# Sums of the first norm in f32 by half spans, V of the first pair beside its own attention, norms of the feed forward spread over three units

## The edit

The very first norm: TensorE sums x itself in f32, against f32 constants (`onesf`), in two halves of four chunks as each half of a span arrives; the casts on ScalarE go, the squares stay in bf16. The sums of all four spans are placed at fixed points between K0, Q0, V0 and K1. VectorE runs the four norms in a row, the variance ahead of the subtractions, and the copies of Q and of V0 go to ScalarE. V1, V2 and V3 of the first pair move into the steps of its own attention; each block of queries waits for its own V. In the feed forward a norm spreads over three units: mean sums and squares at chunk 0 and square sums and variance at chunk 5 of unit u + 1, the reciprocal root on ScalarE behind the gelus of unit u + 2, and the subtractions and multiplications in unit u + 2, one chunk beside each.

```diff
     if s == 0:
         before = []
-        names = ["K0", "Q0", "V0", "K1", "Q1", "V1", "K2", "Q2", "V2", "K3", "Q3", "NK0", "NQ0", "V3", "NX0"]
+        names = ["K0", "Q0", "V0", "K1", "Q1", "K2", "Q2", "K3", "Q3", "NK0", "NQ0", "NX0"]
         for nm in names:
...
         us = pair_units(s, p + 1)
         if s == 0 and p == 0:
-            us = us + [("RL", 0, 0, i) for i in range(8)]
+            us = [("V", 0, 0, i) for i in range(1, 4)] + us + [("RL", 0, 0, i) for i in range(8)]
         items = [(u, j) for u in us for j in range(UNIT_MM[u[0]])]
...
+SUMS_BEFORE = {
+    ("K", 0): [(k, sp, h) for sp in range(2) for h in range(2) for k in "ME"],
+    ("Q", 0): [("M", 2, 0), ("E", 2, 0), ("M", 2, 1), ("E", 2, 1), ("M", 3, 0)],
+    ("V", 0): [("E", 3, 0), ("M", 3, 1), ("E", 3, 1)],
+}
...
     railt = sb("railt", [128, 4096], BF16, O_R[1] + 22528)
-    nxc = [sb("nxc%d" % i, [128, 4096], BF16, O_R[1] + 16384 * i) for i in range(2)]
+    onesf = sb("onesf", [128, 128], F32, O_R[1])
     nsq = [sb("nsq%d" % i, [128, 4096], BF16, O_R[1] + 16384 * i + 8192) for i in range(2)]
...
     ln_done = sem("ln_done")
-    n_cast = sem("n_cast")
+    onesf_set = sem("onesf_set")
     n_sq = sem("n_sq")
...
             bi = (s * NPAIR + p) * 4 + b
             sl = slot(s, p)
-            if t == 0:
+            if s == 0 and p == 0:
+                if kt == 4 * b:
+                    wait_unit_out(pe, ("V", s, p, b))
+            elif t == 0:
                 wait_unit_out(pe, ("V", s, p, 3))
                 wait_unit_out(pe, ("V", s, p, 2))
-                if it == 0:
-                    pe.wait_ge(ones_set, 2 * (s + 1))
+            if it == 0:
+                pe.wait_ge(ones_set, 2 * (s + 1))
             if kt == 0 and bi > 0:
...
             mm.then_inc(l_mm, 1)
-        def first_sums(sp):
-            if sp >= 2:
+        def first_sums(kind, sp, h):
+            if kind == "M":
+                pe.wait_ge(x_in[2 * sp + h], 16)
+            elif sp >= 2 and h == 0:
                 pe.wait_ge(n_var, sp - 1)
-            for c in range(NCH):
-                pe.wait_ge(n_cast, NCH * sp + c + 1)
-                mm = pe.matmul(n_mean_bank(sp), onesm[:], nxc[sp % 2][:, 512 * c:512 * c + 512],
-                               start=(c == 0), stop=(c == 7))
-                if c == 7:
-                    mm.then_inc(n_mean, 1)
-                pe.wait_ge(n_sq, NCH * sp + c + 1)
-                mm = pe.matmul(n_sqr_bank(sp), onesm[:], nsq[sp % 2][:, 512 * c:512 * c + 512],
-                               start=(c == 0), stop=(c == 7))
-            mm.then_inc(n_sqr, 1)
+            for c in range(4 * h, 4 * h + 4):
+                if kind == "M":
+                    mm = pe.matmul(n_mean_bank(sp), onesf[:],
+                                   xbuf[:, c * 2048 + sp * 512:c * 2048 + sp * 512 + 512],
+                                   start=(c == 0), stop=(c == 7))
+                else:
+                    if c % 2 == 0:
+                        pe.wait_ge(n_sq, NCH * sp + c + 2)
+                    mm = pe.matmul(n_sqr_bank(sp), onesm[:], nsq[sp % 2][:, 512 * c:512 * c + 512],
+                                   start=(c == 0), stop=(c == 7))
+            if h == 1:
+                mm.then_inc(n_mean if kind == "M" else n_sqr, 1)
...
                 pe.wait_ge(l_var, 6)
             else:
-                first_sums(0)
+                pe.wait_ge(onesf_set, 1)
             for u in before:
-                if s == 0 and u[0] == "K" and u[3] < 3:
-                    first_sums(u[3] + 1)
+                if s == 0:
+                    for kind, sp, h in SUMS_BEFORE.get((u[0], u[3]), []):
+                        first_sums(kind, sp, h)
                 for j in range(UNIT_MM[u[0]]):
...
                     pe.wait_ge(wff_in[(slot(s, 7) + g) % 2], 16 * (8 * s + g // 2 + 1))
                 for ec in range(NCH):
-                    if ec == 2 and u - 1 in FF_NORMS[s]:
+                    if ec == 0 and u - 1 in FF_NORMS[s]:
+                        norm_sum(FF_NORMS[s][u - 1], False)
+                    if ec == 5 and u - 1 in FF_NORMS[s]:
                         norm_sum(FF_NORMS[s][u - 1], True)
                     if ec == 4 and u + 1 < NU:
                         rail(s, u + 1, 0)
                     if ec == 6 and u + 1 < NU:
                         rail(s, u + 1, 1)
-                    if ec == 7 and u in FF_NORMS[s]:
-                        norm_sum(FF_NORMS[s][u], False)
                     n = (s * NU + u) * NCH + ec
...
             act.activation(hT[u % 2][:, 2048 * h:2048 * h + 2048], psS[:], AF.Gelu).then_inc(gelu, 1)
-        def first_casts(sp, h):
+        def first_squares(sp, h):
             act.wait_ge(x_in[2 * sp + h], 16)
             if sp >= 2 and h == 0:
-                act.wait_ge(n_mean, sp - 1)
                 act.wait_ge(n_sqr, sp - 1)
             for c in range(4 * h, 4 * h + 4):
                 xs = xbuf[:, c * 2048 + sp * 512:c * 2048 + sp * 512 + 512]
-                act.copy(nxc[sp % 2][:, 512 * c:512 * c + 512], xs).then_inc(n_cast, 1)
                 act.activation(nsq[sp % 2][:, 512 * c:512 * c + 512], xs, AF.Square).then_inc(n_sq, 1)
...
             act.activation(nrs[sp % 2][:], nrs[sp % 2][:], AF.Exp, scale=-0.5).then_inc(n_rs, 1)
+        def first_q_out(i):
+            u = ("Q", 0, 0, i)
+            wait_unit_mm(act, u)
+            act.copy(qs[slot(0, 0)][:, 512 * i:512 * i + 512], fbank(UID[u])).then_inc(f_out[UID[u] % 2], 1)
+        def first_v_out():
+            u = ("V", 0, 0, 0)
+            wait_unit_mm(act, u)
+            vv = vs[slot(0, 0)][:, 0:1024].rearrange("p (t c) -> p t c", c=256)
+            pv = fbank(UID[u]).rearrange("p (t c) -> p t c", c=128)
+            act.copy(vv[:, :, 0:64], pv[:, :, 0:64])
+            act.copy(vv[:, :, 192:256], pv[:, :, 64:128]).then_inc(f_out[UID[u] % 2], 1)
         act.wait_ge(crow_set, 1)
         act.copy(crow[:, 1:2], crow[:, 0:1])
-        first_casts(0, 0)
-        first_casts(0, 1)
-        first_mean(0)
-        for sp in range(4):
-            if sp < 3:
-                first_casts(sp + 1, 0)
+        for sp in range(2):
+            first_squares(sp, 0)
+            first_squares(sp, 1)
+            first_mean(sp)
             first_rstd(sp)
-            if sp < 3:
-                first_casts(sp + 1, 1)
-                first_mean(sp + 1)
-            unit(("K", 0, 0, sp))
+        unit(("K", 0, 0, 0))
+        first_squares(2, 0)
+        first_squares(2, 1)
+        first_mean(2)
+        first_rstd(2)
+        first_squares(3, 0)
+        first_q_out(0)
+        first_squares(3, 1)
+        first_mean(3)
+        first_rstd(3)
+        first_v_out()
+        for i in range(1, 4):
+            unit(("K", 0, 0, i))
+            first_q_out(i)
         for s in range(2):
...
             for u in range(NU):
                 if u - 1 in FF_NORMS[s]:
-                    rstd(FF_NORMS[s][u - 1])
+                    mean_out(FF_NORMS[s][u - 1], lbank, l_mean)
                 if u in FF_NORMS[s] and FF_NORMS[s][u][1] == 1:
                     for c in range(NCH):
                         cast(FF_NORMS[s][u], c)
                 if u + 1 < NU:
                     gelus(s, u + 1, 0)
                     gelus(s, u + 1, 1)
-                if u in FF_NORMS[s]:
-                    mean_out(FF_NORMS[s][u], lbank, l_mean)
+                if u - 1 in FF_NORMS[s]:
+                    rstd(FF_NORMS[s][u - 1])
...
             dve.wait_ge(n_msq, sp + 1)
+            dve.wait_ge(n_sqr, sp + 1)
+            dve.tensor_tensor(nrs[sp % 2][:], n_sqr_bank(sp), nrs[sp % 2][:], ALU.subtract).then_inc(n_var, 1)
             for i in range(NCH):
                 c = (i + NV) % NCH
                 dve.tensor_tensor(nst[c][:], xbuf[:, c * 2048 + sp * 512:c * 2048 + sp * 512 + 512],
                                   n_mean_bank(sp), ALU.subtract).then_inc(n_sub, 1)
-                if i == 1:
-                    dve.wait_ge(n_sqr, sp + 1)
-                    dve.tensor_tensor(nrs[sp % 2][:], n_sqr_bank(sp), nrs[sp % 2][:],
-                                      ALU.subtract).then_inc(n_var, 1)
             dve.wait_ge(n_rs, sp + 1)
...
         dve.memset(crow[:, 0:1], 1e-5).then_inc(crow_set, 1)
+        dve.memset(onesf[:], 1.0 / 1024.0).then_inc(onesf_set, 1)
         dve.wait_ge(consts_in, 80)
-        first_norm(0)
+        for sp in range(4):
+            first_norm(sp)
         for s in range(2):
             before, by_step, behind = PLAN[s]
             for u in before:
-                if s == 0 and u[0] == "K" and u[3] < 3:
-                    first_norm(u[3] + 1)
-                unit(u)
+                if s == 1 or u[0] not in ("Q", "V"):
+                    unit(u)
             for it in range(NIT + 2):
...
                     if u == 0:
                         normed((s, 1, 1), ec, 1)
-                    if ec == 2 and u - 1 in FF_NORMS[s]:
```

(16 more changed lines are left out.)

## The program it belongs to

```python
def layernorm(x): return (x - mean(x)) / sqrt(var(x) + 1e-5)

n = layernorm(x)
q, k, v = n @ w_q, n @ w_k, n @ w_v                 # 16 heads x 64
p = softmax(mask_causal(q @ k.T / 8))
x = x + (p @ v) @ w_o
n = layernorm(x).reshape(b, t, 64, 16)              # 64 rails of 16
y = einsum('btri,hrij->bthrj', n, rail_maker)       # 4 heads of the feed forward
z = einsum('bthrj,hrkj->bthrk', y, rail_up_proj)
x = x + gelu(z.reshape(b, t, 16384)) @ w_cproj.T
```

## Where the time went without the edit

| | before |
|---|---|
| time, median of 3 | 3087.86 us (3085.12 to 3089.82) |
| profiled execution: its time, span of the slowest core | 3091.13 us, 3089.6 us |
| spans of the 8 cores | 3077.0 to 3089.6 us |
| busy in the span: TensorE, VectorE, ScalarE, GpSimd | 96%, 47%, 46%, 9% |
| chain of waits that ended last: TensorE, VectorE, ScalarE | 87%, 5%, 3% |
| feed-forward matmuls L594, two targets | 1262.1 and 646.2 us busy |

### Profiler output for the unedited kernel

How to read it: one execution, slowest core, us unless ns; L and a number is a source line. 1 busy time by engine, 2 the same in 40 slices (tenths; PEclk the granted TensorE clock), 3 DMA queues, 4 the chain that set the end, 5 groups by cost and what they waited for, 6 DMA issues and landing times.

```text
span 3089.6 us, 44320 instructions; the slowest of 8 cores (3077.0 to 3089.6 us)
## 1 busy us (share of the span) xinstructions
PE 2957.5 (96%) x15968; PEld 1254.9 (41%) x15968; DVE 1466.2 (47%) x2417; ACT 1430.6 (46%) x1973; POOL 291.3 (9%) x307
## 2 busy tenths in 40 slices
PE   6899999999999999999999999998999999999999
PEld 2434433334443444444444443433344444444444
DVE  6555564673454343333335556547533333333333
ACT  5689897542232222222218989974322222222221
POOL 3223221000000000000012322200000000000000
PEclk8999999999999999999999999999999999999999
DMA  4778767202212210010071110011011001001002
GB/s 121 96 103 96 97 82 123 69 1 96 82 42 82 69 69 28 31 52 28 28 213 37 15 15 14 11 42 55 13 43 55 28 28 55 28 28 49 34 28 109
DMA packets 41556, 177.29 MB, mean 57 GB/s; under 512 B 4418, under 2 KB 4548, under 8 KB 35396
## 3 DMA queue, kind: packets, MB, share of 16 engines
q0 software_dynamic: 8560, 49.55, 12.9%
q1 hardware_dynamic: 32788, 124.90, 11.6%
HBM read 206.16 MB, written 53.48 MB: 84 GB/s over the span
## 4 chain that ended last, share of the span: by engine, by line
PE 87%; DVE 5%; issue 3%; ACT 3%; DMA 1%; POOL 0%; DVEq 0%; SPq 0%; POOLq 0%; ACTq 0%
PE psA L594 37%; PE psF L594 18%; PE psF L393 8%; PE psA L481 8%; PE psS L454 6%; PE psF L399 4%; PE psF L427 3%; PE psS L503 3%; DMA stg<-xt 1%; PE psF L518 1%; DVE ln L890 1%; DVE stg L790 1%; DVE xbuf L927 1%; ACT L628 0%; DVE ln L794 0%
## 5 line engine op out<-in xcount | busy, mean ns | idle before, releaser
L594 PE MATMUL psA<-hT,wff 128*128 128x512 bf16 x5472 | 1262.1, 381 | 2.2 <-DVE xbuf L927 2.2
L677 ACT ACTIVATE hT<-psS 128x2048 bf16<-128x2048 f32 x256 | 480.6, 1877 | 1284.6 <-PE psS L503 1284.5
L927 DVE TENSOR_TENSOR xbuf<-xbuf,psA 128x512 f32<-128x512 f32 x684 | 469.4, 687 | 719.5 <-PE psA L594 719.5
L594 PEld LDWEIGHTS psA<-hT,wff 128*128 128x128 bf16 x5472 | 523.6, 98 | 654.5 <-issue 54.8
L659 ACT ACTIVATE pt<-psS,bias 128x512 bf16<-128x512 f32 (+3 forms) x1280 | 713.3, 630 | 123.6 <-PE psS L454 109.8
L594 PE MATMUL psF<-hT,wff 128*128 128x512 bf16 x2720 | 646.2, 381 | 0.6 <-DVE xbuf L927 0.6
L927 DVE TENSOR_TENSOR xbuf<-xbuf,psF 128x512 f32<-128x512 f32 x340 | 233.6, 687 | 389.5 <-PE psF L594 389.5
L594 PEld LDWEIGHTS psF<-hT,wff 128*128 128x128 bf16 x2720 | 259.8, 98 | 322.9 <-issue 23.9
L481 PE MATMUL psA<-pt,vs 128*128 128x512 bf16 (+3 forms) x1280 | 336.2, 353 | 19.1 <-DVE pt L852 10.7
L454 PE MATMUL psS<-qs,ks 64*128 64x512 bf16 (+3 forms) x1280 | 232.9, 359 | 11.2 <-ACT pt L659 5.9
L865 DVE RECIPROCAL dt<-dt 128x128 f32<-128x128 f32 x256 | 231.6, 930 | 9.4 <-ACT dt L670 8.8
(11 more groups left out here) (79 smaller groups left out, 1197.8 us busy)
## 6 DMA issues: line engine op xcount, KB each, us to landing
wff<-wcpb SPq DMA_DIRECT2D x32, 2048.0 KB, 7.9
wcpb<-wcp POOLq DMA_DIRECT2D x16, 2048.0 KB, 22.0
xbuf<-xt SPq DMA_DIRECT2D x16, 1024.0 KB, 14.5
stg<-xt SPq DMA_DIRECT2D x64, 256.0 KB, 4.1
y<-xbuf SPq DMA_DIRECT2D x64, 256.0 KB, 2.5
wk<-wqkv POOLq DMA_DIRECT2D x16, 256.0 KB, 6.0
wq<-wqkv POOLq DMA_DIRECT2D x16, 256.0 KB, 5.6
wv<-wqkv POOLq DMA_DIRECT2D x16, 256.0 KB, 4.5
```

The lines of the kernel that those rows point to most:

```text
L594: mm = pe.matmul(cbank(u * NCH + ec), wff_of(s, g)[:, 1024 * ec + 128 * f:1024 * ec + 128 * f + 128], hT[u % 2][:, 512 * f:512 * f + 512], ...
L677: act.activation(hT[u % 2][:, 2048 * h:2048 * h + 2048], psS[:], AF.Gelu).then_inc(gelu, 1)
L927: dve.tensor_add(xx, xx, cbank(u * NCH + ec)).then_inc(c_add, 1)
```

## On the chip

Faster: a run takes 1.4% less time than it did.

| | before | after |
|---|---|---|
| time, median | 3089.41 us (with the runs beside those of after) | 3046.33 us |
| ratio, 95% interval | | 0.9861 [0.9846, 0.9875] |
| profiled execution, span | 3091.13, 3089.6 us | 3045.58, 3044.0 us |
| spans of the 8 cores | 3077.0 to 3089.6 us | 3035.6 to 3044.0 us |

The kernel became 1.39% faster, 43 us.

A forecast was written before the change was run, and what follows sets the result against it. TensorE, busy for 96% of the span, was taken as the bound. Start minus 11, first pair plus 5, feed forward minus 28 make minus 34 us; with 4 us taken off for collisions, 3057 us, range 3043 to 3075.

The forecast's parts named there:

- The reciprocal root behind the gelus: Feed forward: TensorE's 17.0 us of waits for gelus held up behind a norm's Ln, Exp and table loads: minus 16 us.
- GpSimd's casts: Feed forward: sums that wait 7.1 us for these casts start one output chunk (1.7 us) later: minus 4 us.
- The clock behind the waits: Feed forward: after a wait TensorE's clock falls; with fewer waits, an estimated minus 8 us.
- No new collisions: Allowance in the forecast: 4 us taken off the gain for new collisions.
- The four norms in a row: Start, on VectorE: norms back to back from about 22 us, 12.1 us each, put K3 at 70.5, 9 us sooner.
- The f32 sums: Start: strongest way to slower; above about 1.1 us each they bind, at 3.3 us 3120 us; chance of slower overall 0.03.
- V beside the attention: V3 no longer between K3 and the scores, 2 us sooner; three V units reappear in the first pair, plus 5 us.

## Looking back

### Why the forecast was right, and where its terms were off

The kernel took 3046.33 us, ratio 0.9861 [0.9846, 0.9875], 43 us less; the forecast was 3057 us within 3043 to 3075. The main cause is the feed forward, 34.0 of the 43 us: TensorE no longer waits there for gelus that stand behind a norm's reciprocal root on ScalarE (17.0 us of waits became 1.0), and its matmuls behind those waits no longer run at the low clock. That this part is the main one was shown by running each part alone: with the feed-forward part alone its two stages took 992.7 and 949.7 us, with the start's part alone 1017.3 and 957.8 us, as before.

**The reciprocal root behind the gelus: right.** The forecast was that TensorE's 17.0 us of waits for gelus fall by 16. They fell to 1.0 us. With only the reciprocal root, and the subtractions and multiplications that need it, moved in the kernel before, the two feed forwards took 997.8 and 950.5 us instead of 1018.1 and 957.9, 27.7 us less. It is the largest single item of the change.

**GpSimd's casts: right, about.** Sums that start one output chunk later were to save 4 of 7.1 us. 3.0 us were saved (4.1 us stay; by the medians of the cores 3.2). What the change does in the feed forward besides the reciprocal root brings 6.3 us in all, with what the clock gives back. The forecast had no term for TensorE's waits for VectorE's additions behind the norms, 2.2 us or more, which went as well.

**The clock behind the waits: right in kind, somewhat small.** The forecast gave it 8 us. By the medians of the six cores whose traces list all instructions, TensorE's busy time in the feed forwards fell by 8.2 and 2.3 us at the same number of instructions, 10.5 us, and its idle time by 22.9 us, where 16 and 4 were forecast. (Slowest core against slowest core it is 14.6 and 22.8 us, but the slowest of before is also the one with the largest busy time.) TensorE's clock has two levels, 2.4 GHz (a granted clock of 1.00) and 1.2 GHz. Before, the second feed forward shows 1.00 almost throughout, but 0.62 over 4 us in which its second wait of 2 us for a gelu ends; in the first, sixteen matmuls behind such a wait took 5.31 us instead of 3.62. That the waits bring the low clock, and not the other way, was tried: with matmuls without use put into these waits in the kernel before, nothing that it waited for was moved forward, yet the other matmuls of the first feed forward ran some 5 us faster (6 us on one core; stage 1012.0 instead of 1018.1 us). In the second feed forward the low clock went too, but the stage did not get shorter: TensorE waited 1.4 us longer for VectorE.

**No new collisions.** 4 us were taken off the gain for them. In the feed forwards none showed; in the first attention, which grew by 8.3 instead of 5 us, one of up to 3 us can't be told from the difference between traces.

**The four norms in a row: right in kind, too small.** 12.1 us each were taken over from before; they took 42.5 us in all, 10.6 each (first at 22.7, K3 at 65.2 us), and the first scores came 15.0 us sooner, not 11. What the forecast missed is that ScalarE now has the reciprocal root ready early, so that GpSimd's two products run under VectorE's subtractions and not beside its multiplications, as they did before, when six multiplications took 5.86 us. Three edits work together here, and no run separates them: the casts are gone, the next squares stand behind the reciprocal root, and the variance stands ahead of the subtractions. With the products held back until the subtractions are done, six multiplications took 5.84 us instead of 3.69, and the four norms took 8.2 us longer. The Trainium skill, "SBUF — State Buffer", section "Who interferes with whom", states that a VectorE instruction with two inputs in SBUF contends with a GpSimd instruction that reads SBUF, while one with at most one such input, outside the 2-port modes, does not. The trace agrees: the multiplications have both inputs in SBUF and slow down, the subtractions have one in PSUM and take 4.86 us for eight either way.

**The f32 sums: the danger did not come true, but it was near.** They were named as the strongest way to slower, with 1.1 us each as the limit. (At 3.3 us each the forecast put the time at 3120 us; its own 70 us on top of 3057 give 3127.) Behind the first four they took 0.90 us each (3.60 us for four, to the end of the last), about four times the 0.216 us at which bf16 matmuls of the same size follow each other, listed as two instructions each. The Trainium skill, "FP8 and Floating Point Precision", section "TensorE Precision Notes", states four passes through the array for true FP32; the measured factor of four agrees. From 30 to 60 us TensorE was busy for 29.98 us, and VectorE waited for sums ahead of the second, third and fourth norm, 0.37, 1.00 and 0.40 us.

**V beside the attention: the loss was foreseen, its alternative was not.** 5 us were forecast for the first attention; it grew by 8.3 us. With V1 to V3 put back ahead of it, it took 513.8 instead of 520.5 us. Since traces of the same code differ by up to 3 us there, V's share is 4 to 7 us, in which the forecast 5 lie. The forecast credited the move with 2 us up to the first scores. From K3 to the scores it did become 2.2 us shorter than before (12.9 instead of 15.1 us on the slowest cores), but the move was no gain against leaving V where it was: with V back, the stretch from the first norm's variance to the scores took 52.4 us instead of 55.2. V1 and V2 fit where TensorE otherwise stands for VectorE, and then K3 took 1.89 us on all eight cores, instead of 3.18 to 3.57. This part of the change is a loss of some 8 us inside a gain of 43.

The terms by size, forecast against measured: start -11 and -15.0, first attention +5 and +8.3, feed forward -28 and -34.0, collisions +4 and none, second attention 0 and -0.3. The forecast was 11 us too high because three gains were sized too small (4 in the start, 6 in the feed forward, 4 held back for collisions) against one loss (3 in the first attention); the time lies 3 us inside the range's lower end. The sums are -30 and -41 us; the medians of the times differ by 43 us, since the stages are medians over cores and the time is that of the slowest.

### What to carry to other kernels

A wait of TensorE costs more than its length: of what the feed forwards gained, 22.9 us were idle time and 10.5 us faster matmuls, mostly behind those waits. Work without a better place belongs into such a wait, ahead of the busy stretch and not inside it (V1 to V3: some 8 us). And before two engines share an elementwise job, look whether their shares can lie under instructions that do not read two operands from SBUF.

### What the runs showed of the hardware

- Multiplications on VectorE from two SBUF operands, 128x512 f32 to bf16: six in 3.69 us alone, in 5.84 us beside two such products on GpSimd, which themselves took 3.25 instead of 2.51 us. In the run that held the products back, the four norms took 8.2 us longer, on every core, though the work was the same and only its order had changed.
- Nine matmuls without any use, issued in each of six waits of 2 us, made the other matmuls of a stage of about 1018 us some 5 us faster, by the busy times (median of six cores; 6 us on one).
- A wait of 1.93 us for a gelu inside a busy stretch was followed by sixteen matmuls in 5.31 us instead of 3.62. The low clock does not follow every time: behind the same wait of 3.69 us at the start, eight matmuls took 1.89 us on three cores of a trace and 2.42 to 3.57 on the other five.
- A single f32 matmul of 128x512 is listed as two instructions. Four in a row took 3.60 us, but the very first four 6.45 us, with a weight load every 0.86 us instead of 0.43, although the trace gives the granted clock as 1.00 there: in its first microseconds the recorded clock of this trace cannot be relied on.
